# Sobel stage: loads of u and of the middle chunk sent one strip ahead, bias products padded to 128 rows

### What does this kernel compute?

```python
edge_x = _depthwise3x3(x, sobel_x, c)
edge_y = _depthwise3x3(x, sobel_y, c)
edges = jnp.concatenate([edge_x, edge_y], axis=1)
fused = jnp.einsum('bchw,oc->bohw', edges, fusion_w) + fusion_b[None, :, None, None]
mu = jnp.mean(fused, axis=1, keepdims=True)
var = jnp.mean(jnp.square(fused - mu), axis=1, keepdims=True)
normed = (fused - mu) * jax.lax.rsqrt(var + EPS)
normed = normed * ln_w[None, :, None, None] + ln_b[None, :, None, None]
return x + jax.nn.gelu(normed, approximate=False)
```

### What was edited?

The four loads of a strip are split. SyncE now issues the first three (xu and the two halves of xm) of strip j + 1 before the last one (xv) of strip j, and the store of x2 follows xv as it did. The bias tile, its split copy and the ones go from 33 rows to 128 rows; the high part of the bias stays in row 0 and the low part in row 32, and the other rows are zero in the bias tile.

```diff
-    KT, PARTS, REST = 3, 33, C - 128
+    KT, PARTS, LOW, REST = 3, 128, 32, C - 128
...
-        for at_ in (0, self.PARTS - 1):
+        for at_ in (0, self.LOW):
...
-    def load(self, sp, t):
+    def load(self, sp, t, which=range(4)):
...
         for i, (ring, rows, lines, src) in enumerate(parts):
+            if i not in which:
+                continue
...
+        self.load(sp, Step(0, 2, NS), range(3))
         for j in range(2, NS):
-            self.load(sp, Step(0, j, NS))
+            if j + 1 < NS:
+                self.load(sp, Step(0, j + 1, NS), range(3))
+            self.load(sp, Step(0, j, NS), (3,))
             if j >= self.SLAG:
                 self.store(sp, Step(0, j - self.SLAG, NS))
...
-        low = slice(self.PARTS - 1, self.PARTS)
+        low = slice(self.LOW, self.LOW + 1)
```

### What does the profiler show before the change?

The page is one execution under the profiler, slowest core; times in us unless marked ns, Lnnn a source line. Parts: engine busy times, 40 slices in busy tenths (PEclk is TensorE's granted clock), DMA queues, the critical chain, the costliest instruction groups (busy, mean ns, idle before and its releaser), DMA issues. The chain is left out here.

```text
span 3553.8 us, 85540 instructions
## 1 busy us (share of the span) xinstructions
PE 3405.2 (96%) x31678; PEld 3285.8 (92%) x31678; DVE 2395.0 (67%) x5939; ACT 1793.4 (50%) x5312; POOL 1048.5 (30%) x1951
## 2 busy tenths in 40 slices
PE   7999999999799999999988869999999899999999
PEld 6888898888699999999978869989999899999999
DVE  5677777777556667666679979979999311125554
ACT  4666666666444444444436656769999100002222
POOL 4233333333244444444423310014444232320000
PEclk9999999999899999999989989999999899999999
DMA  1455566610111211111168865547777788877775
GB/s 36 129 193 192 199 237 234 237 62 24 27 34 47 55 50 52 51 51 51 51 173 256 253 194 186 199 127 197 197 197 197 229 253 253 254 234 228 224 228 174
DMA packets 472784, 556.39 MB, mean 157 GB/s; under 512 B 78259, under 2 KB 331958, under 8 KB 472374
## 3 DMA queue, kind: packets, MB, share of 16 engines
q1 hardware_dynamic: 447030, 531.65, 49.5%
q10 hardware_dynamic: 25344, 19.27, 1.7%
HBM read 392.56 MB, written 271.52 MB: 187 GB/s over the span
## 5 line engine op out<-in xcount | busy, mean ns | idle before, releaser
L1456 PE MATMUL PS<-dw_grid,dw_mats 128*128 128x196 f32 (+1 forms) x3840 | 626.2, 327 | 34.4 <-DVE dw_mats L1388 34.4
L1456 PEld LDWEIGHTS PS<-dw_grid,dw_mats 128*128 128x128 f32 x3840 | 625.4, 192 | 35.0 <-issue 34.9
L1423 ACT ACTIVATE dw_res<-PS,dw_brow 128x196 f32<-128x196 f32 x192 | 81.5, 424 | 696.3 <-PE PS L1456 696.3
L1271 PE MATMUL PS<-mlp_w,mlp_hid 128*128 128x192 f32 x2352 | 414.4, 326 | 0.5 <-ACT mlp_hid L813 0.5
L1384 DVE COPY dw_grid<-X 32x392 f32<-32x392 f32 (+1 forms) x480 | 290.3, 605 | 163.1 <-PE PS L1456 148.9
L1683 PEld LDWEIGHTS PS<-gain,down_hid 128*128 128x128 f32 x2352 | 384.1, 191 | 4.4 <-DMA down_hid<-scratch_hid 4.4
L1683 PE MATMUL PS<-gain,down_hid 128*128 128x192 f32 x2352 | 384.4, 327 | 3.9 <-DMA down_hid<-scratch_hid 3.9
L1271 PEld LDWEIGHTS PS<-mlp_w,mlp_hid 128*128 128x128 f32 x2352 | 378.6, 190 | 0.8 <-ACT mlp_hid L813 0.8
L813 ACT ACTIVATE mlp_hid<-PS,mlp_b 128x256 f32<-128x256 f32 x588 | 246.9, 471 | 112.0 <-PE PS L804 111.9
L1671 DVE TENSOR_TENSOR X<-PS,down_x 128x192 f32<-128x192 f32 x196 | 70.0, 357 | 318.4 <-PE PS L1683 315.2
L813 ACT ACTIVATE hid_hid<-PS,hidw_b 128x256 f32<-128x256 f32 x588 | 240.9, 470 | 37.9 <-PE PS L804 37.9
(11 more groups left out here) (228 smaller groups left out, 9301.2 us busy)
## 6 DMA issues: line engine op xcount, KB each, us to landing
scratch_hid<-hid_hid SPq DMA_DIRECT2D x196, 384.0 KB, 3.8
down_hid<-scratch_hid SPq DMA_DIRECT2D x196, 384.0 KB, 4.1
scratch_wide<-scratch_taps SPq DMA_DIRECT2D x64, 960.0 KB
dw_raw<-scratch_wide SPq DMA_DIRECT2D x96, 640.0 KB, 4.3
scratch_wide<-scratch_taps SPq DMA_DIRECT2D x64, 768.0 KB
dw_raw<-scratch_wide SPq DMA_DIRECT2D x96, 512.0 KB, 3.4
scratch_u<-mlp_u SPq DMA_DIRECT2D x56, 378.0 KB, 3.0
att_x<-in_x SPq DMA_DIRECT2D x196, 96.0 KB, 1.9
```

The source lines that it names most:

```text
L1271: last = nc.tensor.matmul(psD[i], hid[:, p.buf(2), m, i * 128:(i + 1) * 128], w2[:, m, :], start=(m == 0), stop=(m == MC - 1))
L1456: last = nc.tensor.matmul(dst[:, :, ys, :], m, src, start=(i == 0), stop=(i == len(steps) - 1))
```

### How long did it take before?

| | |
|---|---|
| median of 3 runs | 3555.85 us (3554.12 to 3565.03) |
| profiled execution, its own time | 3555.59 us |
| its span | 3553.8 us |
| PE busy | 3405.2 us (96%) |
| DVE busy | 2395.0 us (67%) |
| ACT busy | 1793.4 us (50%) |
| mean granted TensorE clock | 0.981 |

### What happened to the run time?

Change in run time: -0.34%.

The kernel after takes 3545.38 us, the median of 7 runs (3541.65 to 3551.46), against 3555.85 us before (median of 7). The ratio is 0.9966, with a 95% interval of 0.9953 to 0.9979. Measured once more on another occasion it took 3548.69 us (11 runs) against 3556.53 us, ratio 0.9980 (0.9971 to 0.9989). So the change makes the kernel faster by 0.2 to 0.3%. The intervals overlap at 7.5 to 10.3 us (0.9971 and 0.9979 of the times before).

The account below looks back on a forecast made before the run. VectorE was taken to set the Sobel stage's pace, so only its idle time could be won. The terms -5 + 1.5 + 2.5 gave about -1 us: 3554 us, range 3545 to 3564, with 0.72 for within 0.3%.

Parts of the forecast that it names:

- That VectorE sets the pace, and that only its idle time can be won: Sobel stage: VectorE paces; an earlier load returns only its idle time, about 2.7 us in 50, near 11 us over 200.
- That 5 us of waits vanish and 1 to 2 us come back as waits for Gelu: Sobel strips: xu waits of 4.7 us vanish, perhaps 0.7 us more near the start; 1 to 2 us return as Gelu waits.
- That nothing is won by the padding: Bias products, 23.7 us in all: same 384 columns with 128 rows as with 33, in TensorE's slack; counted as nothing.
- That the start costs 2 to 3 us: Sobel stage's start: 1036 KB of strip 3 ahead of strip 2's xv, 4 us at most at 252 GB/s; counted 2 to 3.
- That a late xv in every strip would be the way to a slower kernel: Sobel stage: xv late, 0.5 us wait in each of 26 strips, kernel 3569 us; chance 0.13 of slower by over 0.3%.

### Why was the prediction wrong?

**The main cause of the outcome.** The kernel became 7.8 to 10.5 us faster by its medians. Most of that is the steady part of the Sobel stage: its 22 periods between strips 5 and 27 went from 203.76 to 193.85 us, because xu now comes in time. Its issue used to stand in SyncE's order behind that of the xv one strip earlier, which waits for xv's only buffer; it came 7.7 to 9.4 us ahead of the use, and the load took 6.6 to 9.2 us to land. Now it is issued 16.2 to 17.2 us ahead. With the kernel before left as it was and only the xu load cut to one line of nine, so that it landed within 6.9 us, the same 22 periods took 193.82 us. With the new order alone they took 195.48 us, and with the padding alone 204.50 us.

**That VectorE sets the pace, and that only its idle time can be won.** This was right. Its idle time was put at about 11 us over the steady strips, 9.9 us of it came back, and VectorE's busy time per 50 us rose from 47.27 to 49.45 us.

**That 5 us of waits vanish and 1 to 2 us come back as waits for Gelu.** This is the step that failed; the gain of 3.5 us was 9.9 us. The 4.7 us of waits for xu did vanish, as forecast. But the other idle time was taken to stay or to grow, and it shrank. The 2.7 us of waits for TensorE in the steady strips (three of 0.9 us), which the prediction gave no term of their own, went to zero. The waits for Gelu between strips 5 and 27 went from 1.7 to 0.7 us instead of growing. That is 8.4 of the 9.9 us; the other 1.5 us are in gaps that the views of waits don't list.

**How VectorE came to wait for TensorE.** In the kernel before, TensorE's granted clock fell to 0.50 of full speed, which is 1.2 of 2.4 GHz, three times in the steady strips. Each time it had stood idle some 1.5 to 1.6 us ahead of the strip, and its 42 products took 8.77 us instead of 7.09. VectorE then waited 0.9 us for them. Two of the three falls came in strips whose xu had been late (by 0.6 and 0.5 us), and so did the three falls beyond strip 5 with the padding alone, while six traces with xu in time had none beyond strip 5. By this pattern those waits were echoes of the late xu. A delay doesn't always bring a fall: seven short operations added to VectorE in the kernel after left TensorE idle for 1.7 us each time, and its clock stayed up. The first fall of the kernel before, at strip 5, was no such echo. It also happened with xu in time, with the new order alone and with xv of strip 2 put back ahead, and it was missing in both traces of the kernel after, with the seven added delays and with the short load. In the two traces that have it as their only fall the 22 periods took 1.6 us more (195.48 and 195.39 against 193.85 us). By this price about 1.6 of the 9.9 us belong to a fall that comes and goes and that no run ties to the late xu.

The length of the idle time doesn't decide by itself whether the clock falls: between strips 5 and 27 the kernel before stood idle for 1.5 us or more ahead of ten strips, up to 1.87 us, and kept its clock in seven of them. What exactly starts a fall stays open.

**That nothing is won by the padding.** No run contradicts this. Alone it measured a ratio of 0.9991 (0.9982 to 1.0), so a small gain isn't excluded, but its stage was not shorter (287.93 against 286.29 us). The bias products took 394 ns with 128 rows and 391 ns with 33. The Trainium skill, page "TensorE: Matmul & The Clock Gate", section "Why this matters for your kernels", says that a single product with K = 32 takes the same time as one with K = 128; these rows, with 33 in place of 32, agree.

**That the start costs 2 to 3 us.** The mechanism was right, and the size was off. With 1036 KB of strip 3 ahead of it, xv of strip 2 was waited for 4.14 us instead of 0.17 us, and the five first strips took 4.2 us more. The estimate divided bytes by the mean rate and then shaded the 4 us down; the upper bound was the better number. Putting that xv back ahead shortened these strips by 2.9 us, but only 1.3 us remained at the stage's end, as the clock fell at strip 5 in that trace. The first five strips vary by themselves too: with the padding alone and the old order they took 1.1 us more than before.

**That a late xv in every strip would be the way to a slower kernel.** This didn't happen. xv landed later, 5.8 us after its issue rather than 4.2 us in the median, but it was needed only 7.7 to 8.4 us after it, and no steady strip waited for it.

**What stays open.** The stage by itself gained 5.9 us in the traces (+4.2 at the start, -9.9 in the steady part, -0.2 at the end), and 5.8 us when the kernel was measured again. The medians gained 10.5 and 7.8 us. The first edge came 2.9 us earlier in the profile after; it also came 2.0 and 2.6 us earlier in the two experiments that kept the old order of loads, so this is a difference between executions and not the change. Whether the remaining 2 us or more of the medians is chance or a real effect wasn't settled. One sign points at the padding: the granted clock, averaged over a kernel's runs, was 0.981 before and with the new order alone, and 0.983 with the padding alone and with the whole change (with the short load and 33 rows it was 0.982). What that is worth in time no run separates; with the padding alone the median was 0.9 us lower.

### What carries over to other kernels?

Before pricing an earlier load, compare its landing time, the maximum and not the median, with the shortest lead from its issue to its use: 6.6 to 9.2 us against 7.7 us meant a wait in eight of 22 strips. Then don't count only the waits that name the load. When one engine sets the pace and is irregularly late, the short waits it has for other engines can be echoes of the same lateness, so the bound is all of its idle time, here 11 us, of which 9.9 us came back. Not all of that need be the load's doing: look for the same waits in runs where the load is in time. And price the start by itself: each load moved ahead is one that something else waits behind, once, when the pipeline is empty.

### What did the runs show of the hardware?

GpSimd's power operation on 128x7 elements took 1.51 to 5.11 us, by its position against VectorE's three long operations (the addition to X, the product and the addition of the rows, 1.55 us each). Here are the operation and its neighbours on VectorE, before:

```profile
1873.15 5.11 POOL L929 TENSOR_TENSOR sobel_rs<-sobel_ve,sobel_mhalf 128x7 f32<-128x7 f32 x1
...
1873.88 1.54 DVE L993 TENSOR_TENSOR X<-X,sobel_f 128x1344 f32<-128x1344 f32 x1
1875.34 1.54 DVE L999 TENSOR_TENSOR sobel_f<-sobel_f,sobel_row 128x1344 f32<-128x1344 f32 x1
1876.92 1.56 DVE L1001 TENSOR_TENSOR sobel_f<-sobel_f,sobel_row 128x1344 f32<-128x1344 f32 x1
```

And the same operation in the even rhythm after, where VectorE's addition began 1.74 us behind it:

```profile
1872.46 2.18 POOL L934 TENSOR_TENSOR sobel_rs<-sobel_ve,sobel_mhalf 128x7 f32<-128x7 f32 x1
```

In the steady strips of all traces, each one of 5.11 us (four before, five with the padding alone, one each with the new order alone and with xv of strip 2 put back ahead, none after) began 0.72 to 0.73 us ahead of the addition and ended about when the third long operation did; with a lead of 1.73 us it took 2.18 us. The likely reading is that VectorE held it up; no run took VectorE's operations away to show it, and the profiler's spans on GpSimd are rough. The Trainium skill, page "SBUF — State Buffer", section "Who interferes with whom", says that a VectorE instruction with two inputs in SBUF contends with a GpSimd instruction that reads SBUF, over a pair of ports that one of them holds exclusively, and that the order of issue decides who blocks. The 5.11 us operations agree with the first part. They don't fit the second, if whoever begins first is to go first: GpSimd had begun 0.73 us earlier, and still it was the one that took longer, while VectorE's three operations kept their 1.54 to 1.56 us. The 2.18 us ones, which overlap the addition by 0.44 us without delaying it, show no blocking.

Padding also removed a small gap. With 33 rows the weight load of the fusion products stood idle 5.0 us over 28 strips, about 0.2 us each, behind the bias products; with 128 rows that gap doesn't appear in the waits. TensorE had slack here, and no gain from it was measured.
